# Attention heads in pairs on the two halves of the TensorE array, with window loads split by rows

## The diff under test

Two heads now share one column of q_rows and k_rows: 64 rows each (parts and the rows of the clipped positions interleaved, built as one image in DRAM), one in partitions 0 to 63 and one in 64 to 127. The matmuls of the raw products and of the base scores alternate between the two heads. A slot pair works on a pair of heads, half of a pair's blocks in each slot; raw products run three pairs ahead, window loads one pair ahead, with 4 window buffers for 3 and 6 skewed buffers in DRAM for 4. Scores and raw products take turns in a ring of four PSUM banks. Each window load is split in two, for partitions 0 to 63 and 64 to 127, of 192 columns each; the two 64x64 transposes of a head become fp32 matmuls over 128 rows. The preparation of the next batch starts two slots earlier, and the start fills images in DRAM in place of constant rows in SBUF.

```diff
 NG = NH // QG
-LEAD = 4
+NPAIR = NH // 2
+PLEAD = 3
+PREP = 2
 RING = 3
+RPAIRS = RING * QG // 2
 KW = T - SPAN
 WIN = 256
 WT = 576
 WSLOT = 3 * WT + WIN
-NW = 3
...
-ROWS = CONST + 9
+HROWS = 64
+ROW_STEP = HROWS // D
+Q_END_ROWS = (6, 7, 14), (15, 22, 23)
+K_END_ROWS = 30, 31, 38
...
-S_BANK, PT_BANK, PV_BANK, RAW, AUX = 0, 3, 5, 6, 7
+RING_BANKS = 0, 1, 2, 6
+PT_BANK, PV_BANK, AUX = 3, 5, 7
+
+
+def score_count(u, i):
+    return 8 * (u // 2) + 2 * i + u % 2
+
+
+def raw_count(u, side):
+    return 4 * (u // 2) + 2 * side + u % 2
+
+
+def ring_order():
+    seq = []
+    for u in range(-H, NH + H):
+        for half in range(2):
+            k, i = u // 2, 2 * (u % 2) + half
+            if 0 <= k < NPAIR:
+                seq += [("s", score_count(2 * k + a, i)) for a in range(2)]
+            if half == 0 and 0 <= k + PLEAD < NPAIR:
+                seq += [("r", raw_count(2 * (k + PLEAD) + a, u % 2)) for a in range(2)]
+    return seq
+
+
+RING_SEQ = ring_order()
+RING_AT = {item: i for i, item in enumerate(RING_SEQ)}
+
+
+def ring_bank(kind, count):
+    return RING_BANKS[RING_AT[kind, count] % 4]
 
...
-        q_rows = sb("q_rows", [ROWS, RING * QG, T], BF16)
-        k_rows = sb("k_rows", [ROWS, RING * QG, 2, KW], BF16)
+        q_rows = sb("q_rows", [P, RPAIRS, T], BF16)
+        k_rows = sb("k_rows", [P, RPAIRS, 2, KW], BF16)
...
-            def load_skewed(u):
-                sp.wait_ge(w_out[u % 2], 2 * slot_count(u, 2))
+            def skew_at(u, side):
+                return ((u % SK) * 2 + side) * P * NB * WIN + P
+
+            def load_query_side(u):
+                sp.wait_ge(w_out[0][u % 2], slot_count(u, 2))
                 if u >= NW:
-                    sp.wait_ge(scored, 4 * (u - NW) + 4)
-                    sp.wait_ge(s_ps, 4 * (u - NW) + 4)
+                    sp.wait_ge(scored, score_count(u - NW, NB - 1) + 1)
                 else:
                     sp.wait_ge(zero_set, 2)
-                src = (u % SK) * 8 * P * WIN + P
-                dst = bass.AP(winc, (u % NW) * WSLOT, [[NW * WSLOT, P], [WT, NB], [1, WIN]])
-                sp.dma_start(dst, bass.AP(skew_dram, src, [[WIN - 1, P], [P * WIN, NB], [1, WIN]])).then_inc(c_in[u % NW], 16)
-                sp.dma_start(winp[:, u % NW, :, :], bass.AP(skew_dram, src + NB * P * WIN, [[WIN - 1, P], [P * WIN, NB], [1, WIN]])).then_inc(p_in[u % NW], 16)
-
-            def write_skewed(u, k):
-                sp.wait_ge(m_done, 2 * u + k + 1)
+                for r0 in (0, SPAN):
+                    dst = bass.AP(winc, r0 * NW * WSLOT + (u % NW) * WSLOT + r0, [[NW * WSLOT, SPAN], [WT, NB], [1, WIN - SPAN]])
+                    src = bass.AP(skew_dram, skew_at(u, 0) + r0 * NB * WIN, [[NB * WIN - 1, SPAN], [WIN, NB], [1, WIN - SPAN]])
+                    sp.dma_start(dst, src).then_inc(c_in[u % NW], 16)
+
+            def load_key_side(u):
+                sp.wait_ge(w_out[1][u % 2], slot_count(u, 2))
+                if u >= NW:
+                    sp.wait_ge(s_ps, score_count(u - NW, NB - 1) + 1)
+                else:
+                    sp.wait_ge(zero_set, 2)
+                for r0 in (0, SPAN):
+                    src = bass.AP(skew_dram, skew_at(u, 1) + r0 * NB * WIN, [[NB * WIN - 1, SPAN], [WIN, NB], [1, WIN - SPAN]])
+                    sp.dma_start(winp[r0:r0 + SPAN, u % NW, :, r0:r0 + WIN - SPAN], src).then_inc(p_in[u % NW], 16)
+
+            def write_skewed(u, side):
+                sp.wait_ge(m_done, raw_count(u, side) + 1)
                 if u >= SK:
                     v = u - SK
-                    sp.wait_ge((c_in, p_in)[k][v % NW], slot_count(v, NW))
+                    sp.wait_ge((c_in, p_in)[side][v % NW], 2 * slot_count(v, NW))
                 else:
                     sp.wait_ge(gaps_zeroed, 16 * (SK + 1))
-                dst = bass.AP(skew_dram, ((u % SK) * 8 + NB * k) * P * WIN + P, [[WIN, P], [P * WIN, NB], [1, P]])
-                sp.dma_start(dst, stage[:, u % 2, NB * k:NB * (k + 1), :]).then_inc(w_out[u % 2], 16)
+                dst = bass.AP(skew_dram, skew_at(u, side), [[NB * WIN, P], [WIN, NB], [1, P]])
+                sp.dma_start(dst, stage[:, u % 2, NB * side:NB * (side + 1), :]).then_inc(w_out[side][u % 2], 16)
...
+        def write_k_parts(eng, i):
+            j, step, count = ROWS_OF_PART[1][i]
+            for img in (1, 2):
+                dst = bass.AP(qk_img.tensor, img * IMG + j * T, [[ROW_STEP * T, P], [step * T, count], [1, T]])
+                eng.dma_start(dst, part[i][:, 1, :].unsqueeze(1).to_broadcast([P, count, T])).then_inc(parts_out, 16)
...
-                    for g in range(QG * n - RING, QG * n):
-                        sp.wait_ge(stacked[g % RING], stack_count(g))
+                for g in range(QG * n - RING, QG * n):
+                    sp.wait_ge(stacked[g % RING], stack_count(g))
                 sp.wait_ge(qk_parts, n + 1)
-                for k in range(2):
-                    for i in range(3):
-                        write_parts(sp, k, i)
+                for i in range(3):
+                    write_q_parts(sp, i)
+                    write_k_parts(sp, i)
...
             def stack(g):
-                n, r0, h0 = g // QG, ring(QG * g), QG * (g % QG)
+                n, h0 = g // QG, QG * (g % QG)
+                g0 = 2 * (g % RING)
                 sp.wait_ge(parts_out, 16 * N_PARTS * (n + 1))
                 if g >= RING:
                     sp.wait_ge(s_ps, 16 * (g - RING) + 16)
-                else:
-                    sp.wait_ge(q_fixed, g + 1)
-                    sp.wait_ge(k_fixed, 2 * g + 2)
                 done = stacked[g % RING]
-                sp.dma_start(q_rows[0:QK_ROWS, r0:r0 + QG, :], parts_dram[0, h0:h0 + QG, :, :].rearrange("h r t -> r h t")).then_inc(done, 16)
+                sp.dma_start(q_rows[:, g0:g0 + 2, :], qk_img[0, h0:h0 + QG].rearrange("(g a) r t -> (a r) g t", a=2)).then_inc(done, 16)
                 for seg in range(2):
                     k0 = SPAN * (1 - seg)
-                    sp.dma_start(k_rows[0:QK_ROWS, r0:r0 + QG, seg, :],
-                                 parts_dram[1, h0:h0 + QG, :, k0:k0 + KW].rearrange("h r t -> r h t")).then_inc(done, 16)
...
+                    sp.dma_start(k_rows[:, g0:g0 + 2, seg, :],
+                                 qk_img[2 - seg, h0:h0 + QG, :, k0:k0 + KW].rearrange("(g a) r t -> (a r) g t", a=2)).then_inc(done, 16)
...
-                if 0 <= u + 2 < NH:
-                    load_skewed(u + 2)
+                h, p = u % H, u // H - 1
+                hp, n = (u + PREP) % H, (u + PREP) // H + 1
+                k = u // 2
+                if u % 2 == 0 and 0 <= k + 1 < NPAIR:
+                    for a in range(2):
+                        load_key_side(2 * (k + 1) + a)
+                    for a in range(2):
+                        load_query_side(2 * (k + 1) + a)
...
-                    write_skewed(u + LEAD, 1)
+                if 0 <= k + PLEAD < NPAIR:
+                    for a in range(2):
+                        write_skewed(2 * (k + PLEAD) + a, u % 2)
+                if hp == 7 and 0 < n < B:
+                    parts_to_dram(n)
+                if hp == 8 and 0 < n < B:
+                    ends_to_dram(n)
+                if (u + 9) % QG == 0 and 0 <= (u + 9) // QG < NG:
+                    stack((u + 9) // QG)
 
             def load_shared(b):
                 if b == 0:
...
-            def raw(u, k):
-                h, r = u % H, ring(u)
-                if u == 0:
-                    pe.wait_ge(tab_in, 16 * 2)
-                pe.wait_ge(stacked[(u // QG) % RING], stack_count(u // QG))
-                pe.wait_ge(m_done, 2 * u + k)
-                kf = k_rows[0:QK_ROWS, r, :, :].rearrange("p s t -> p (s t)")
+            def bank_free(kind, count):
+                at = RING_AT[kind, count]
+                if at >= 4:
+                    was, n = RING_SEQ[at - 4]
+                    pe.wait_ge(scored if was == "s" else m_done, n + 1)
+
+            def raw_pair(k, side):
+                heads = 2 * k, 2 * k + 1
+                if k == 0:
+                    pe.wait_ge(tab_in, 32)
+                g = heads[0] // QG
+                pe.wait_ge(stacked[g % RING], stack_count(g))
+                for u in heads:
+                    bank_free("r", raw_count(u, side))
                 for t in range(NB):
-                    if k == 0:
-                        left = q_rows[0:QK_ROWS, r, t * P:(t + 1) * P]
-                    else:
-                        off = (t - 1) * P if t > 0 else KW - SPAN
-                        left = kf[:, off:off + P]
-                    last = mm(ps[:, RAW, t * P:(t + 1) * P], left, tables[k][:, h, :])
-                last.then_inc(raw_ps, 1)
-
-            def scores(u, i):
-                o, r = 4 * u + i, ring(u)
-                bank = S_BANK + o % 3
-                if o >= 3:
-                    pe.wait_ge(scored, o - 2)
+                    for u in heads:
```

(161 more changed lines are left out.)

201 lines of the change are left out of this document (92 added, 109 removed).

## The program it belongs to

```python
Q = _heads(x @ Wq.T + bq); K = _heads(x @ Wk.T + bk); V = _heads(x @ Wv.T + bv)   # 8 x 16 heads x 512 x 8
rel_pos = jnp.clip(rel + ATT_SPAN, 0, 2 * ATT_SPAN - 1)        # rel = key - query, ATT_SPAN = 64
p2c_pos = jnp.clip(-rel + ATT_SPAN, 0, 2 * ATT_SPAN - 1)
scores = jnp.einsum('bhqd,bhkd->bhqk', Q, K) * scale
c2p = jnp.take_along_axis(einsum('bhqd,shd->bhqs', Q, pos_key) * scale, rel_pos, -1)
p2c = jnp.take_along_axis(einsum('bhkd,shd->bhks', K, pos_query) * scale, p2c_pos, -1)
probs = softmax(scores + c2p + swapaxes(p2c, -1, -2)); ctx = probs @ V; out = ctx @ Wo.T + bo
```

## The kernel as it stood

| stretch, us | TensorE | VectorE | ScalarE | GpSimd | clock | DMA share | GB/s |
|---|---|---|---|---|---|---|---|
| 0 to 60 | 20.89 | 41.89 | 17.52 | 27.33 | 0.67 | 0.86 | 227 |
| 60 to 300 | 230.28 | 159.27 | 171.32 | 128.17 | 0.96 | 0.99 | 288 |
| 300 to 600 | 283.60 | 198.44 | 215.02 | 168.98 | 0.97 | 0.96 | 274 |
| 600 to 900 | 285.81 | 204.66 | 219.87 | 172.03 | 0.97 | 0.98 | 282 |
| 900 to 980 | 76.92 | 43.58 | 51.20 | 17.35 | 1.00 | 0.50 | 143 |
| 980 to 1218 | 198.23 | 102.41 | 65.10 | 96.83 | 0.98, 0.91 | 0.46, 0.63 | 139, 195 |

### Profiler output for the unedited kernel

The page is one execution under the profiler, slowest core; times in us unless marked ns, Lnnn a source line. Parts: engine busy times, 40 slices in busy tenths (PEclk is TensorE's granted clock), DMA queues, the critical chain, the costliest instruction groups (busy, mean ns, idle before and its releaser), DMA issues.

```text
span 1218.7 us, 25043 instructions
## 1 busy us (share of the span) xinstructions
PE 1095.7 (90%) x8215; PEld 788.9 (65%) x8215; DVE 750.2 (62%) x2101; ACT 740.0 (61%) x1312; POOL 610.7 (50%) x583
## 2 busy tenths in 40 slices
PE   4299999999999999999899899999999988999980
PEld 3176667665666666676667666666666557999980
DVE  7676567685657665766767576667655463333336
ACT  2377677876766676668667777777777511333330
POOL 5355246547534863675376558626242221444445
PEclk8589999998989999999999999999989999999995
DMA  9899998998898999998998999999976352666646
GB/s 254 206 304 269 307 304 248 287 311 253 238 301 248 284 264 302 279 261 264 320 292 245 291 292 282 264 310 277 306 236 173 84 157 60 201 207 207 202 149 211
DMA packets 372044, 303.14 MB, mean 249 GB/s; under 512 B 26845, under 2 KB 360222, under 8 KB 371774
## 3 DMA queue, kind: packets, MB, share of 16 engines
q1 hardware_dynamic: 360896, 288.00, 82.2%
q0 software_dynamic: 4544, 9.38, 2.1%
q10 hardware_dynamic: 6478, 4.17, 1.2%
HBM read 202.56 MB, written 100.92 MB: 249 GB/s over the span
## 4 chain that ended last, share of the span: by engine, by line
PE 64%; DVE 11%; DMA 8%; SPq 5%; issue 4%; ACT 4%; POOL 3%; DVEq 0%; POOLq 0%
PE ps L511 39%; PE ps L612 13%; PE ps L514 9%; DMA winp<-skewed 6%; DVE score L1194 2%; POOL expert_rows L1049 2%; ACT pT L870 1%; DVE stage L1183 1%; ACT score L876 1%; DMA pT<-expert_rows 1%; POOL x_pair L998 1%; ACT L901 1%; ACT L899 1%; SPq L372 1%; PE ps L787 1%
## 5 line engine op out<-in xcount | busy, mean ns | idle before, releaser
L1006 POOL TENSOR_TENSOR mask_t<-mask_sb,D_sb 128x512 f32<-128x512 f32 x256 | 265.6, 1048 | 355.9 <-DVE stage L1183 355.8
L1194 DVE CUSTOM_DVE_ANT_0 score<-ps,winc 128x512 f32<-128x512 f32 x512 | 332.8, 686 | 127.8 <-PE ps L514 122.7
L870 ACT ACTIVATE pT<-ps 128x512 f32<-128x512 f32 x512 | 278.7, 595 | 208.1 <-PE ps L612 201.6
L876 ACT ACTIVATE score<-score,low 128x512 f32<-128x512 f32 x512 | 341.5, 720 | 16.4 <-DVE low L1194 16.1
L612 PE MATMUL ps<-id_sb,score 128*128 128x128 f32 x2048 | 281.3, 282 | 9.9 <-ACT pT L870 9.9
L612 PEld LDWEIGHTS ps<-id_sb,score 128*128 128x128 f32 x2048 | 231.9, 144 | 21.0 <-issue 10.4
L514 PE MATMUL ps<-id_sb,winp 128*128 128x128 f32 (+1 forms) x1024 | 235.8, 288 | 0.0
L1183 DVE TENSOR_TENSOR stage<-ps,mask_t 128x512 f32<-128x512 f32 x256 | 176.0, 688 | 77.8 <-PE ps L511 64.1
L511 PE MATMUL ps<-k_rows,q_rows 73*128 73x320 bf16 (+3 forms) x1024 | 202.4, 279 | 16.0 <-DMA winp<-skewed 15.7
L514 PEld LDWEIGHTS ps<-id_sb,winp 128*128 128x128 f32 (+1 forms) x1024 | 137.5, 142 | 70.7 <-issue 29.6
L511 PE MATMUL ps<-pT 128*128 128x128 f32 (+1 forms) x940 | 160.9, 328 | 6.9 <-DMA pT<-in_wpq 6.1
(11 more groups left out here) (197 smaller groups left out, 989.3 us busy)
## 6 DMA issues: line engine op xcount, KB each, us to landing
skewed<-stage SPq DMA_DIRECT2D x256, 256.0 KB, 4.1
winc<-skewed SPq DMA_DIRECT2D x128, 512.0 KB, 5.3
winp<-skewed SPq DMA_DIRECT2D x128, 512.0 KB, 6.5
pT<-in_w_cat SPq DMA_DIRECT2D x39, 576.0 KB, 4.0
k_rows<-parts SPq DMA_DIRECT2D x64, 168.0 KB
q_rows<-parts SPq DMA_DIRECT2D x32, 192.0 KB
parts<-part SPq DMA_DIRECT2D x14, 384.0 KB
pT<-expert_rows SPq DMA_DIRECT2D x39, 130.0 KB, 2.2
```

The source lines that it names most:

```text
L870: act.activation(pT[:, u % NPT, :, i * P:(i + 1) * P], ps[:, PT_BANK + o % 2, :].rearrange("p (n q) -> p n q", n=NB), ACT.Copy).then_inc(p ...
L876: act.activation(score[:, o % NS, :], score[:, o % NS, :], ACT.Exp, scale=-1.0, bias=low[:, o % NS:o % NS + 1]).then_inc(exps, 1)
L1006: pool.tensor_tensor(mask_t[:, 2 * (u % 2) + k, :, :], mask_sb[:, :].unsqueeze(1).to_broadcast([P, NB, P]), D_sb[:, n % 2, k, :, h].unsque ...
L1194: dve.tensor_tensor_reduce(score[:, o % NS, :], ps[:, S_BANK + o % 3, :], winc[:, w0:w0 + T], -1.0, 3.0e38, ALU.add, ALU.min, low[:, o % N ...
```

## Timing with the edit

Slower: a run takes 4.5% more time than it did.

The changed kernel takes 1273.36 us (median of 4 runs, 1272.7 to 1277.33), the kernel before, run beside it, 1218.88 us (1212.8 to 1226.88); runs over 1.5% above the fastest of their kernel, here one of 1239.09 us, count as slow and are left out of every comparison. The ratio is 1.0448 with a 95% interval of 1.0369 to 1.0528: 4.5% or 54 us slower, where 1130 us was forecast.

What follows compares the result with a forecast made beforehand. The prediction took TensorE as the bound over 128 heads, falling from 7.1 to 6.1 us a head, with transfers the next bound near 6.2 us. At 6.3 us: 1219 - 102 + 13 = 1130 us, range 1070 to 1190 us.

Steps and rivals of the forecast that it cites:

- The saving of TensorE work: Base scores and raw products: two heads on the array's two halves cost half, 0.87 us a head less on TensorE.
- The window transposes: TensorE, per head: grouping window transposes saves perhaps 0.2 us; two 64x64 transposes as full fp32 matmuls cost 0.1 us more.
- I take 6.3 us: Time per head in the attention loop after the change, from 7.1 us; 0.8 us times 128 heads is 102 us.
- burstier transfers: Per head in the loop: pairs make transfers burstier, so 6.3 us is taken where the transfers need near 6.2 us.
- the transfers' term: DMA engines, per head: 0.96 of 7.1 us busy, about a tenth of the bytes gone, so near 6.2 us needed.
- the forecast's own sum: Whole kernel: 1219 us, less 102 us in the loop, plus 13 us of prologue, gives 1130 us.
- The prologue: Start of the kernel: about 5 MB more written, 18 us at 280 GB/s, of which 13 us is counted.
- The other side of the forecast: Loop and prologue: no overlap of halves, packets by number, ring waits; 1270 us. Slower by over 1% had chance 0.09.
- Its two other terms: Loop: packets cost by number rather than bytes; the four-bank PSUM ring makes TensorE wait 0.2 us a head for VectorE.

## Looking back

### Why the prediction was wrong

The forecast was 1130 us with a range of 1070 to 1190 us and 84% for faster; the kernel takes 1273 us, 4.5% more than before.

**The main cause of the slowdown is a stall in GpSimd's program, which a changed order on two queues brought about.** In the first slots of each batch GpSimd adds the mod rows to the residual, makes masks and splits the next batch's queries and keys (10.2 us in the trace). The change moved the split into the residual's slot, and it put eight window loads (5.7 us of SyncE's queue) in front of the loads of the residual and the mod rows, where two (1.2 us) had stood. GpSimd stood still 11.2 us for these rows in the batch looked at, 70.5 us in all after 13.7 us before, then worked through the split, and the next masks were late; VectorE, TensorE's banks and TensorE stood behind them, TensorE for 5.0 us in that batch, and the clock fell to 1.2 GHz for 10.2 us. With the residual alone moved two slots later the kernel took 1221.2 us in place of 1273.4 us, the time of the kernel before, and with the two loads alone issued ahead of the windows 1232.6 us. So 52 us, all of the slowdown in the final time, hang on this place, and 41 of them on the late issue of two loads.

**The saving of TensorE work was right.** Forecast was that two heads on the two halves of the array, each at half the cost, save 0.87 us a head. By the starts of the matmuls at full clock, a head's base scores and raw products took 1.64 us before and 0.84 us after: 0.80 us less. The window transposes were forecast to save 0.1 us net and saved 0.11 us (1.25 to 1.14 us), but not for the reason given. The forecast took 0.46 us in place of 0.22 us as the price of transposes that follow another shape, and counted on grouping them. In the chain of the kernel before, both kinds follow base scores of 73 rows; the dearer one holds a transpose of 64 rows, and the change did away with those.

**The step that failed is "I take 6.3 us" a head.** It was 7.43 us (713.1 us for 96 heads). The step took the loop to run at the rate of its fullest resource, and it went wrong in two places.

The first is the waits, which it put at next to nothing (0.1 us a head for burstier transfers). All engines work through fixed orders, and every one waits where its order says. GpSimd, busy for half of the span, isn't in the forecast; I read in the diff that the batch's preparation was shifted by two slots and did not lay GpSimd's work side by side with its new neighbours. The stall cost 0.54 us of the 7.43. With it out, a head takes 6.89 us (661.2 us for 96), still 0.6 us over the forecast.

The second is the transfers' term, "they need near 6.2 us", mis-sized because it counted bytes. The bytes of a head did fall by a tenth (1.95 to 1.79 MB), but the DMA engines' time, share times length, did not: 0.97 x 7.02 = 6.8 us before, 0.92 x 7.43 = 6.8 us in the changed kernel, 0.99 x 6.89 = 6.8 us with the residual moved. A head still has 1,024 window packets, and one of 768 bytes took 51 ns (median) where one of 1024 bytes took 46 ns. Put into the forecast's own sum, 6.85 us a head and the 21 us of prologue below give an estimate of 1219 - 32 + 21 = 1208 us, near the 1221 us without the stall and outside the stated range. So the forecast would have failed without the stall too, and the stall made of "no gain" a loss.

**Where the rest of the gain went.** With the residual moved, TensorE's busy time for 96 heads, put at full clock, is 76 us less than before (621.9 to 546.3 us), but the time only 12 us: idle time took 49 us (34.9 to 83.8 us), and the lower clock 14 us (TensorE was busy in it for 62.2 us after 33.3 us, of which half is lost). The chain that ended last left TensorE (64% of the span before, 37% now) for SyncE's queue (5 to 18%), VectorE (11 to 19%) and the transfers (8 to 13%). Over the whole kernel 19 us are won from first to last score, and the later start eats them: the first score stands at 79.0 us in place of 59.1 us. So 1221 us equals the kernel before, with an interval of the ratio from 0.996 to 1.0045.

Two parts of the idle time were moved one at a time, in the kernel that still had the stall. With the raw products issued behind the transposes and no longer straight behind the base scores, the kernel took 1262.2 us, 11 us less, and TensorE's waits for VectorE's scores fell from 24.8 to 9.3 us in 300 us. With whole window loads it took 1260.7 us, 13 us less, though they moved 34 MB more: the packets fell by 53,000 and the DMA engines' time to 0.88 x 7.28 = 6.4 us a head. Neither was tried with the stall out. Whether the transfers, at a share of 0.99, hold that kernel's loop is therefore open, and so is what the two edits would bring there together.

**The prologue was mis-sized:** 13 us forecast, 21.0 us measured to the first score (59.1 to 80.2 us). The forecast counted 5 MB more; up to the first score the changed kernel moved 20.7 MB and the kernel before 13.3 MB. From 20 to 60 us the changed kernel moves 322 and 304 GB/s with hardly any work on the engines from 40 to 60 us. That the filling of images causes this delay is argued from the trace; no run tested it.

**The other side of the forecast** named no overlap of the halves, packets by number and waits of 0.2 us a head at the ring of four banks, 1270 us. The time came out there by chance: the halves overlap, and the largest loss is one that this case didn't have. Its two other terms are real. Moving the raw products gave 11 us and whole windows 13 us, and what ended TensorE's waits was a score of VectorE for 66.8 us from 186 to 900 us, 0.7 us a head, in the changed kernel and for 64.9 us with the residual moved. That names the last to come, and not what had made VectorE late.

**A fix that failed** shows how tight the queue is. SyncE stands up to 3.4 us for the landing of the end rows before it loads the next four heads' rows, and the windows behind it come late. With these rows loaded one slot later the kernel took 1286.9 us, 13 us more: TensorE then waited for the rows, 28.7 us in 300 us after 1.7 us, although GpSimd caught up meanwhile and VectorE's waits for masks fell from 51.7 to 5.9 us.

### What to carry to other kernels

When work is moved by some slots, write down for each in-order engine and for each DMA queue what now stands next to it, small loads too: a 320 KB load behind 1.5 MB of window loads, and 10 us of work behind its wait, cost 52 us where the fullest engine had been relieved of 0.9 us in each of 128 heads. A saving on the fullest engine is worth what the second order of waits leaves of it; here those 0.9 us a head brought 0.13 us of time in the loop once the stall was out. When a load's rows are cut shorter, don't scale its time by bytes: read from a trace what a packet of either size takes, and count packets and issues.

### What the runs showed of the hardware

- Matmuls of 64 rows on the two halves of the array ran together without alternating in the program. With one head's four raw products ahead of the other's, the records show both streams at once, 0.01 to 0.02 us apart, and the kernel took 1222.5 us after 1221.2 us with alternation. The Trainium skill says in "TensorE: Matmul & The Clock Gate", section "The mechanism", that the engine has a reorder window and pulls a weight load ahead when it targets another group of rows. The run agrees. The same section says that the matmuls themselves start and end strictly in program order. The records differ: the fourth products of both heads, marked by their semaphore, are the seventh and eighth to start in all 124 separate groups of eight, where by strict order one of them would be the fourth.
- The passage from matmuls of 48 or 64 rows to matmuls of more rows cost a fixed time: in the kernel before, the fourth raw product (48 rows) started at 504.145 us and the base score (73 rows) at 504.293 us, 0.148 us where 0.056 us is the step between raw products. In the changed kernel the last raw product (64 rows) started at 509.858 us and the window transpose (128 rows) at 510.005 us, 0.147 us. From 73 to 128 rows there was no such price: 0.083 us (median) behind a base score of 192 columns. The Trainium skill's "TensorEngine Tiling (Array Packing)", section "Key Properties", says that a change of the tiling mode drains the engine; the trace agrees.
- A packet of 768 bytes took as long as one of 1024 bytes or longer: 51 ns (median; mean 52.6) in the changed kernel, after 46 ns (mean 52.3) before. Packets of 512 bytes took 27 ns in both, and one of 4096 bytes 159 ns (mean 190) with whole window loads.
- A stop of 5.0 us cost more than itself: the clock fell to its lower level (1.2 GHz) while TensorE stood still and stayed there for 10.2 us, 7.1 us of them behind the stop, in which eight transposes took 1.9 us in place of 1.04 us.
